# Other orders of the steps that four engines take in a pipeline over 16 rows

### What is the reference?

```
x = layernorm(x + rwkv6_attention(x))   # token mixing (MIX), then a decayed scan over tokens (WKV)
x = layernorm(x + top2_of_8_small_experts(x))          # router by scores and prototypes (FFN)
x = layernorm(x + gru_scan(x))                         # gates z and h, scan along the row (GRU)
x = layernorm(x + top2_of_8_experts_with_capacity(x))  # tokens in order, 2 * 8192 / 8 slots each
```

### What was edited?

The tables `PE_ORDER`, `ACT_ORDER`, `DVE_ORDER` and `POOL_ORDER` get a new order and other lags. `SP_ORDER`, `FILL` and the code of every step stay as they are. A lag one larger at the head of a table is the same place in the endless sequence as a lag at its tail: `(FFN, 9, 2)` at the tail of a table and `(FFN, 9, 3)` at its head both follow what the turn before ended with.

```diff
--- before.py
+++ after.py
@@ -581,30 +581,30 @@
             (MIX, 0, 0), (WKV, 7, 1), (MIX, 2, 0),
         )
         PE_ORDER = (
-            (WKV, 0, 1), (FFN, 11, 3), (WKV, 18, 2), (WKV, 1, 1), (MIX, 2, 0), (FFN, 12, 3), (WKV, 2, 1),
-            (MIX, 3, 0), (WKV, 20, 2), (WKV, 3, 1), (FFN, 13, 3), (MIX, 4, 0), (GRU, 0, 3), (GRU, 1, 3),
-            (WKV, 21, 2), (WKV, 4, 1), (MIX, 5, 0), (FFN, 0, 2), (WKV, 5, 1), (MIX, 6, 0), (FFN, 1, 2),
-            (WKV, 6, 1), (GRU, 4, 3), (FFN, 3, 2), (MIX, 7, 0), (WKV, 7, 1), (MIX, 8, 0), (WKV, 8, 1),
-            (WKV, 9, 1), (GRU, 6, 3), (WKV, 10, 1), (FFN, 5, 2), (MIX, 9, 0), (MIX, 11, 0), (MIX, 13, 0),
-            (GRU, 9, 3), (FFN, 9, 2), (MIX, 16, 0), (FFN, 10, 2),
+            (FFN, 9, 4), (MIX, 16, 2), (FFN, 10, 4), (WKV, 1, 2), (WKV, 18, 3), (FFN, 11, 4), (WKV, 2, 2),
+            (WKV, 20, 3), (FFN, 12, 4), (MIX, 2, 1), (FFN, 13, 4), (WKV, 3, 2), (GRU, 0, 4), (WKV, 21, 3),
+            (WKV, 4, 2), (GRU, 1, 4), (MIX, 3, 1), (FFN, 0, 3), (WKV, 5, 2), (MIX, 4, 1), (FFN, 1, 3),
+            (FFN, 3, 3), (WKV, 6, 2), (MIX, 5, 1), (MIX, 6, 1), (GRU, 4, 4), (FFN, 5, 3), (WKV, 7, 2),
+            (MIX, 7, 1), (WKV, 8, 2), (WKV, 9, 2), (MIX, 8, 1), (WKV, 10, 2), (GRU, 6, 4), (MIX, 9, 1),
+            (MIX, 11, 1), (MIX, 13, 1), (WKV, 0, 1), (GRU, 9, 4),
         )
         ACT_ORDER = (
-            (MIX, 16, 1), (FFN, 11, 3), (WKV, 19, 2), (MIX, 2, 0), (WKV, 20, 2), (GRU, 0, 3), (WKV, 21, 2),
-            (GRU, 1, 3), (FFN, 0, 2), (FFN, 1, 2), (GRU, 4, 3), (WKV, 7, 1), (WKV, 8, 1), (MIX, 8, 0),
-            (FFN, 4, 2), (GRU, 6, 3), (FFN, 6, 2), (WKV, 12, 1), (MIX, 10, 0), (MIX, 12, 0), (MIX, 13, 0),
-            (PICK, 1, 3), (MIX, 14, 0), (FFN, 9, 2),
+            (MIX, 14, 2), (FFN, 9, 4), (WKV, 19, 3), (MIX, 16, 2), (FFN, 11, 4), (WKV, 20, 3), (GRU, 0, 4),
+            (MIX, 2, 1), (WKV, 21, 3), (GRU, 1, 4), (FFN, 0, 3), (FFN, 1, 3), (FFN, 4, 3), (WKV, 7, 2),
+            (GRU, 4, 4), (WKV, 8, 2), (FFN, 6, 3), (GRU, 6, 4), (MIX, 8, 1), (WKV, 12, 2), (MIX, 10, 1),
+            (MIX, 12, 1), (MIX, 13, 1), (PICK, 1, 4),
         )
         DVE_ORDER = (
-            (MIX, 0, 0), (WKV, 0, 1), (MIX, 1, 0), (WKV, 18, 2), (WKV, 1, 1), (WKV, 19, 2), (WKV, 2, 1),
-            (FFN, 12, 3), (GRU, 12, 4), (MIX, 3, 0), (MIX, 20, 1), (WKV, 3, 1), (FFN, 13, 3), (MIX, 4, 0),
-            (WKV, 21, 2), (WKV, 4, 1), (GRU, 1, 3), (MIX, 5, 0), (GRU, 2, 3), (WKV, 5, 1), (GRU, 3, 3),
-            (MIX, 6, 0), (FFN, 1, 2), (WKV, 6, 1), (GRU, 5, 3), (FFN, 2, 2), (MIX, 7, 0), (WKV, 7, 1),
-            (WKV, 9, 1), (FFN, 4, 2), (GRU, 7, 3), (FFN, 6, 2), (PICK, 0, 3), (WKV, 13, 1), (FFN, 8, 2),
-            (GRU, 11, 3), (FFN, 10, 2), (FFN, 11, 2),
+            (WKV, 2, 2), (FFN, 12, 4), (WKV, 21, 3), (FFN, 13, 4), (WKV, 3, 2), (WKV, 4, 2), (MIX, 3, 1),
+            (GRU, 1, 4), (GRU, 2, 4), (WKV, 5, 2), (FFN, 1, 3), (MIX, 4, 1), (GRU, 3, 4), (FFN, 2, 3),
+            (WKV, 6, 2), (MIX, 5, 1), (WKV, 7, 2), (MIX, 6, 1), (GRU, 5, 4), (MIX, 7, 1), (FFN, 4, 3),
+            (WKV, 9, 2), (FFN, 6, 3), (GRU, 7, 4), (PICK, 0, 4), (WKV, 13, 2), (FFN, 8, 3), (MIX, 0, 0),
+            (WKV, 18, 2), (WKV, 0, 1), (FFN, 10, 3), (FFN, 11, 3), (WKV, 1, 1), (GRU, 11, 4), (GRU, 12, 4),
+            (WKV, 19, 2), (MIX, 1, 0), (MIX, 20, 1),
         )
         POOL_ORDER = (
-            (WKV, 13, 2), (GRU, 10, 4), (FFN, 12, 3), (MIX, 4, 0), (WKV, 21, 2), (GRU, 16, 4), (MIX, 5, 0),
-            (GRU, 5, 3), (FFN, 2, 2), (MIX, 6, 0), (FFN, 5, 2), (MIX, 7, 0), (MIX, 8, 0),
+            (GRU, 5, 4), (FFN, 5, 3), (MIX, 5, 1), (GRU, 10, 4), (MIX, 6, 1), (MIX, 7, 1), (MIX, 8, 1),
+            (WKV, 13, 2), (FFN, 12, 3), (WKV, 21, 2), (GRU, 16, 4), (MIX, 4, 0), (FFN, 2, 2),
         )
 
         FILL = 5
```

### Where does the old version spend its time?

The page is one execution under the profiler, slowest core; times in us unless marked ns, Lnnn a source line. Parts: engine busy times, 40 slices in busy tenths (PEclk is TensorE's granted clock), DMA queues, the critical chain, the costliest instruction groups (busy, mean ns, idle before and its releaser), DMA issues. The chain is left out here.

```text
span 1225.8 us, 23364 instructions
## 1 busy us (share of the span) xinstructions
PE 933.8 (76%) x7952; PEld 620.3 (51%) x7952; DVE 784.8 (64%) x2141; ACT 563.8 (46%) x1436; POOL 602.1 (49%) x500
## 2 busy tenths in 40 slices
PE   4677888888888888888888888877543999999600
PEld 2344545555554555554555455554322888888400
DVE  4536756767777775676777777653422777777465
ACT  0233344453544534344354453432222888888435
POOL 0214145374563644537356364462432466666676
PEclk9988979999999897999999989996555999999855
DMA  9920001101011010101101101010001232333175
GB/s 200 176 38 36 27 10 44 34 29 39 13 43 34 26 43 9 43 23 37 37 15 43 34 26 42 1 58 6 6 8 41 78 88 87 93 99 103 43 241 175
DMA packets 48466, 68.20 MB, mean 56 GB/s; under 512 B 6390, under 2 KB 31296, under 8 KB 48288
## 3 DMA queue, kind: packets, MB, share of 16 engines
q1 hardware_dynamic: 31776, 48.40, 16.1%
q0 software_dynamic: 8192, 14.97, 3.8%
q10 hardware_dynamic: 8448, 4.20, 1.1%
HBM read 31.49 MB, written 38.01 MB: 57 GB/s over the span
## 5 line engine op out<-in xcount | busy, mean ns | idle before, releaser
L1334 POOL TENSOR_TENSOR ln_rstd<-ln_var,powers 128x4 f32<-128x4 f32 x48 | 49.0, 1021 | 275.9 <-DVE ln_var L1233 210.4
L482 POOL DMA_INDIRECT parts<-tile_out,tile_dest x128 | 137.4, 1073 | 95.6 <-issue 64.7
L1383 POOL DMA_INDIRECT slots_in<-x_rows,slot_scatter x128 | 133.0, 1039 | 50.3 <-issue 50.3
L1136 DVE COPY_PREDICATED att<-mask,wkv_banks 128x512 f32<-128x512 uint32 x112 | 81.1, 724 | 101.0 <-PE wkv_banks L757 100.9
L1340 POOL TENSOR_TENSOR mixed<-mixed,x_in 128x512 f32<-128x512 f32 x80 | 91.9, 1157 | 66.1 <-DVE mixed L1096 65.8
L436 DVE TENSOR_TENSOR act_low<-act_h,act_high 128x512 fp32r<-128x512 f32 x128 | 85.4, 688 | 54.5 <-ACT act_high L386 54.5
L757 PE MATMUL wkv_banks<-recep,key 64*64 64x64 f32 x3072 | 68.9, 229 | 34.4 <-DVE key L1126 29.3
L1334 POOL TENSOR_TENSOR rc<-rc_sq,powers 128x32 f32<-128x32 f32 x16 | 86.7, 5420 | 9.9 <-DVE rc_sq L1190 9.9
L757 PEld LDWEIGHTS wkv_banks<-recep,key 64*64 64x64 f32 x3072 | 56.0, 138 | 60.5 <-issue 58.4
L386 ACT CAST act_high<-act_h 128x512 fp32r<-128x512 f32 x128 | 76.0, 623 | 0.0
L715 PE MATMUL mix<-lora,lora_bz 128*128 128x512 f32 x128 | 73.3, 659 | 2.2 <-ACT lora L898 2.2
(11 more groups left out here) (270 smaller groups left out, 2607.4 us busy)
## 6 DMA issues: line engine op xcount, KB each, us to landing
slots_in<-empty_slot SPq DMA_DIRECT2D x8, 1040.0 KB, 21.7
tile_in<-slots_in SPq DMA_DIRECT2D x32, 260.0 KB, 2.7
parts<-no_output SPq DMA_DIRECT2D x16, 512.0 KB, 3.7
part_in<-parts SPq DMA_DIRECT2D x16, 512.0 KB, 4.6
expert_par<-experts SPq DMA_DIRECT2D x8, 514.5 KB, 4.4
x_in<-x_t SPq DMA_DIRECT2D x16, 256.0 KB, 2.6
x_res<-x_t SPq DMA_DIRECT2D x16, 256.0 KB, 2.9
out_dram<-y_out ACTq DMA_DIRECT2D x16, 256.0 KB, 2.9
```

The source lines that it names most:

```text
L482: nc.gpsimd.indirect_dma_start(parts, bass.IndirectOffsetOnAxis(ap=tile_dest[:, u, r:r + 1], axis=0), tile_out[:, b, r, :], None, bounds_c ...
L1136: v.copy_predicated(att[:, :, :, :], mask[:, step, :].unsqueeze(1).unsqueeze(1).to_broadcast([P, HEADS, SUB, 64]), by_head).then_inc(sem[" ...
L1334: return g.tensor_tensor(out, in_, powers[:, which, 0:n], ALU.pow)
L1383: g.indirect_dma_start(slots_in, bass.IndirectOffsetOnAxis(ap=slot_scatter[:, n * SUB + c:n * SUB + c + 1], axis=0), x3_rows[:, n, c, :], ...
```

### How fast was the old version?

| | before |
|---|---|
| median time (3 runs) | 1241.18 us (1238.2 to 1277.73) |
| span of the profiled execution | 1225.8 us |
| granted TensorE clock, mean | 0.890 |
| PE busy | 933.8 us (76%) |
| DVE busy | 784.8 us (64%) |
| POOL busy | 602.1 us (49%) |
| ACT busy | 563.8 us (46%) |

### What was predicted before the run?

TensorE was taken to set the pace, with waits: 42.1 us of work plus about 4.3 us of waits make a 46.4 us turn, 3.2 us less; 14 such turns save 45 us, 1241 - 45 = 1196 us, range 1160 to 1245 us.

### What happened to the run time?

New time over old: 0.9073, so faster.

| | before | after |
|---|---|---|
| median time | 1240.81 us (1238.2 to 1277.73, 4 runs) | 1122.49 us (1120.63 to 1124.32, 4 runs) |
| ratio, 95% interval | | 0.9073 [0.9036, 0.9110] |
| span of the profiled execution | 1225.8 us | 1122.5 us |
| granted TensorE clock, mean | 0.890 | 0.899 |
| PE busy | 933.8 us (76%) | 902.4 us (80%) |

The change made the kernel 9.3% faster, and the forecast of 1196 us lay too high. On one and the same chip the kernel before falls into two groups of times (1224.69 to 1231.1 us at a granted clock of 0.881 to 0.891, and 1267.23 to 1272.75 us at 0.853 to 0.858), and every ratio here leaves the upper group of a kernel out, which is why a median of few runs can lie far from its ratio.

The account below looks back on a forecast made before the run.

Parts of the forecast that it names:

- TensorE sets the pace, but not alone; three waits matter: In the 16-row stage: TensorE busy 84.83 of 100 us, three waits 35.4 of 400 us, 4.4 us a turn.
- A turn keeps 42.1 us of work and about 4.3 us of waits: One turn of the 16-row stage falls from 49.6 to 46.4 us, 3.2 us less.
- About 14 turns, and filling and draining stay as they are: About 14 full turns win 3.2 us each, 45 us together; filling and draining, ruled by one row's latency, win nothing.
- The order is mostly a rotation: With lags unrolled, only level 0 ahead of the rank product, wider-spaced scan levels and later mix products truly move.
- The long piece of scatters and powers on GpSimd (POOL) remains: POOL's 18.8 us piece could delay logits and receptance product some 5 us a turn: 1268 us; slower by over 2%: 0.13.

### Why was the prediction wrong?

The direction was right, the size was not: 1196 us with a range from 1160 to 1245 us was forecast, 1122.49 us were measured, ratio 0.9073 [0.9036, 0.9110].

The main cause of the outcome is that TensorE's idle time in a turn of the pipeline fell from 8.12 to 2.61 us over three turns, in a turn that went from 50.08 to 43.94 us (from 8.05 to 3.22 us over nine turns before and ten after). TensorE and VectorE had been waiting for each other by turns. The rest is TensorE's busy time: over the whole program the same matmuls took 31.4 us less of it, at a mean granted clock of 0.899 instead of 0.890, against 71.9 us less idle time.

The new tables do two things at once: they free the router's chain of a row (five steps that VectorE and GpSimd take by turns between TensorE's router product and its rank product) from VectorE's copy of the scan's state, and they put more TensorE work under that chain. The stretch between these two products shrank from 23.96 to 22.33 us at the same clock while TensorE's work in it rose from 16.52 to 18.84 us; the other stretch shrank from 25.85 to 21.40 us.

That these belong together is what tables joined from the old and the new order showed. With the scan's start alone in the new order the time stayed (ratio 0.998 [0.9939, 1.0022], 7.62 us idle a turn). With everything but the scan's start it fell to 0.9617 [0.9494, 0.974], 5.02 us idle. Cutting that part again, the token mixing alone made the kernel slower (1.0534 [1.0463, 1.0606], 10.67 us idle) and the router's and GRU's steps alone left it where it was (0.9954 [0.9911, 0.9998], 8.31 us idle). Why each partner needs the other is read from the traces; no run moved a single step, and two small steps moved only where mixing, router and GRU steps all did.

Point by point:

- *TensorE sets the pace, but not alone; three waits matter (for the scan's scaled keys, for GpSimd's additions, for the chosen experts).* Right, but not all of it. They were 35.4 us in 400 us before, and of the three only the one for the keys is left in three turns after, 0.5 instead of 1.8 us each. But before they made up only 4.2 of the 8.12 us of idle time in a turn. The other 3.9 us, short waits for VectorE and ScalarE of under 1 us each for the most part, had no part in the forecast and fell too.
- *A turn keeps 42.1 us of work and about 4.3 us of waits, so it wins 3.2 us.* This is the step that failed, by its size. The work came out at 41.33 us, the waits at 2.61 us, and 6.14 us were won (5.7 us in the mean of all 15 turns). The three waits alone gave 3.6 us, more than the whole forecast, and the others 1.9 us more. The forecast went by one turn of 49.6 us and 7.5 us of idle time, where three turns gave 50.08 and 8.12 us, and it kept 4.3 us of waits without naming one that would stay. It also had no term for the clock: over nine turns before and ten after the work of a turn fell from 42.77 to 40.93 us.
- *About 14 turns, and filling and draining stay as they are.* Failed too. Between the first and the last row's start lie 15 turns, which won 85.9 us. From the last row's start to the experts the time fell from 193.6 to 177.9 us, 15.7 us more. Together that is 101.6 of the 103.3 us between the profiled spans. The forecast had 45 us. The pipeline was taken to begin at about 90 us; its first product on a mixed input starts at 19.6 us.
- *The order is mostly a rotation, which as such does nothing.* Right in that it brings nothing: with the old order only rotated, TensorE stood idle 8.09 us a turn (8.62 us over nine turns, where the kernel before has 8.05). The time even rose by 1.65% [1.26, 2.05], at a granted clock of 0.880 instead of 0.890 over the profiled program.
- *The long piece of scatters and powers on GpSimd (POOL) remains, and might cost more than is won.* It remains, and leaves a mark: VectorE waits 0.8 us a turn for the router's power, and TensorE 1.4 us for the state, which VectorE now copies behind the router step that needed the power. It costs nothing like 5 us, since the additions and the variance power stood ready in time: TensorE no longer waits for them in these turns. In the kernel before, halving the router's power from 5.42 to 2.89 us left the idle time at 8.07 us; no run halved it in the new order.

The Trainium skill, page "Perfetto Trace Analysis", section "Optimization Strategy", says to look for the gaps of the engine that should be saturated and to make what it waits for start sooner, and that a gap which repeats can mean too few buffers. The first agrees with this trace: TensorE's wait of 1.8 us for the chosen experts is gone where VectorE takes the router's steps ahead of the state copy. As to the second, the gaps here repeated in every turn and went from 8.12 to 2.61 us with no buffer changed; the order of the steps had made them.

### What carries over to other kernels?

When two in-order engines keep each other waiting by turns, add up the idle time of both in one period (here 8.12 us on TensorE and 13.5 us on VectorE of 50.08 us) before pricing a new order by its few longest waits: these waits are one loop, and may go together. Find the longest chain of one row, take off it whatever waits for the busiest engine's other work, and put that engine's independent work under it; here moving the router's steps alone brought nothing, and moving the mixing's alone cost 5%. Judge such a change by the idle time of a whole turn over as many turns as the trace has, apart from the busy time, in which the granted clock hides: three turns gave 5.51 us of idle time won, nine and ten turns 4.83 us.

### What did the hardware show?

With GpSimd's router power cut to half its columns in the kernel before, a turn of the profiled execution took 54.6 us each time. From the rank product to the next router product TensorE was busy in it for 28.60 us, where the kernel before took 23.98 us for the same 275 matmul records:

```profile
334.68:364.69 30.01, 28.60 (x275) 16.23 (x276) 18.40 (x50) 9.47 (x22) 9.92 (x10) 0.83 0.10 33
389.29:419.31 30.02, 28.61 (x275) 16.25 (x276) 18.41 (x50) 9.47 (x22) 9.92 (x10) 0.83 0.09 33
```

The granted clock was 0.83 there against 1.00, in the same place of every turn, and this alone is worth 4.2 us a turn. The waits recur with the turn, and the clock fell at the same steps each time. The kernel before has executions of about 1270 us at a clock of 0.856 and others of about 1227 us at 0.886, with the same instructions; that the slower ones fall into such a rhythm is likely, but no trace of one is at hand to show it. In its profiled execution one stretch in nine did so: 31.67 us at a clock of 0.78, from 478.09 us on, where the others took 25.8 to 26.0 us at 1.00. The Trainium skill, page "TensorE: Matmul & The Clock Gate", section "HAM oscillation — how this bites in real kernels", tells of a kernel that waits in every step of its loop and starts each on the lower clock; the rows above agree in kind, with waits of TensorE of 1.9 us at most.

That is also the part of the gain that the idle time doesn't show: four runs after lie within 3.7 us of each other at a clock of 0.899 to 0.905, and the turns of the changed kernel have 41.33 us of busy time, against 43.25 us where only the scan's start is left in its old order.
